# A quantised convolution with two layer norms: norm scales made in one ScalarE operation, a doubling moved to ScalarE, and one copy put ahead of the normalisations

## Chip, cores and metric

One NeuronCore of a Trainium2 chip. The metric is the device time of one execution in microseconds (us), median over runs. Engines are named as the profile does: PE (TensorE, matrix products), PEld (its weight loads), DVE (VectorE), ACT (ScalarE), POOL (GpSimd) and SP (SyncE, which issues the transfers).

## What is computed

The input `x` has 16 images of 128 channels, 64 by 64. The first half of the layer is a layer norm over channels, an 8-bit quantiser ("dac"), a cubic, and three 3x3 convolutions whose outputs are quantised to integers, clipped ("adc") and combined as 4, 2 and 1. The second half is a layer norm over channels again, a 128x128 product, a batch norm over all tokens, and a recurrence over the 4,096 tokens of an image. Cut to what matters:

```python
v = jnp.round(jnp.clip(ln_c(x) * input_factor, -1, 1) * 127) / 127 * 0.6
fv = patches(v) + 0.1 * patches(v) ** 3
outs = [conv(fv, (g_pos - g_neg)[i]) for i in range(3)]
mem = adc(outs[2]) + adc(outs[0]) * 4 + adc(outs[1]) * 2 + adc(outs[2]) * 1
x = x + mem * output_factor + bias
t = tokens(x)
wx = batchnorm(ln_t(t) @ W.T)
y[n] = sigmoid(wx[n] + y[n - 1] @ V.T)
out = from_tokens(t + y)
```

Since set 2 is counted twice, the sum is 2 * (2 * R0 + R1 + R2) with R0, R1, R2 the clipped integers of the sets 0, 2 and 1 in the kernel's order of sets (0, 2, 1), and the factor 2 outside lies in the output scale.

## The kernel before

**Two phases.** `phase1` does all up to the batch norm's statistics, in 32 half images of 2 x 1,024 values per channel; `phase2` runs the recurrence. The change touches `phase1` alone. The names of the profile are those of the code: `arena` is one large buffer that holds most working arrays.

**Steps.** Each engine runs its own list of instructions, written out by hand, and the engines meet only at semaphores (`st.wait` against a count). A list goes by steps `g0` from -3 to 33, of which the steps 2 to 25 are a loop of six rounds with four steps each; every engine has that loop. A step works at several places of a pipeline at once: it *prepares* half image g0+3 (layer norm, quantiser), *transforms* half image g0+2, *convolves* half image g0, and does the *tail* of half image g0-1 (output scale, residual, second layer norm, product with W).

**PE in a step.** There are 18 convolution units (3 sets i with 6 components c; 9 matmuls of 512 columns each), and between them, at places `j` = 0, 2, 4, ... 16, small groups: `transpose_q` (L991, quantised tokens into `ln_bank`), `transpose_t` (L1006, tail values into `ln_bank`), `times_w` (L1013, the product with W into `w_bank`) and `transpose_w` (L1019, back, in the same `w_bank`). The tail has four units u: `times_w(u)`, then ACT's `w_normalise(u)` (L553) out of `w_bank`, then `transpose_w(u)` into it, then ACT's `copy_wx(u)` (L564) out of it into `wx_buf`. There is one `w_bank`, so `times_w(u+1)` waits for `copy_wx(u)`. In one step `times_w(2)` stands at j = 14, ahead of components 2 and 3 of the last set. `ln_bank` is shared too: `transpose_t(0)` (j = 4) and `transpose_t(2)` (j = 12) wait for `cubic` (L766), DVE's reading of `transpose_q`'s result.

**The prepare part.** For h = 0, 1: DVE takes statistics (`stats_x`, `means_x`), ACT the square root (`std_x`, L482), DVE in `reciprocal_x` the reciprocal, the scale (times `input_factor` and 127, L747) and the shift -mean x scale (`nm_x`, L750), ACT in `normalise` (L489) eight times scale and shift on 128 columns into 16-bit integers, DVE clips them (`dac_clip`, L757), PE transposes, ACT squares (L497) and DVE makes the cubic.

**The convolution's end.** For each set: `copy_m1` and `copy_m3` (L528, L534) on ACT; `sums_12`, `sums_34` (L804), `middle_rows`, `outer_rows` (L825) and `adc_clip` (L830) on DVE. After two sets, `sum_two` (L837) makes 2 * R0 + R1, and `sum_last` (L844) adds R2 in the next step. Then ACT's `scale_out` (L545) and POOL's `residual` (L372) follow.

**What sets the order.** Each engine's order is the order of the calls in its `step`. On ACT, the middle of a step reads: `copy_m1(1)`, `high_parts(0)`, `copy_wx(0)`, `copy_m3(1)`, `std_t(1)`, `w_normalise(1)`, `square` of half image g0+3, `high_parts(1)`, `std_x(1)`, `normalise(1)`, `copy_wx(1)`, `copy_m1(2)`, `high_parts(2)`, `four_times`, `std_t(2)`. A wait of one call holds all that stand behind it on that engine.

Of the kernel before, what the change touches and what calls it, by code (L numbers as in the profile page):

```python
# [24 lines left out]
IMAGES, CH, SIDE = 16, 128, 64  # L25
# [56 lines left out]
def phase1(nc, x, x_tok, g_pos, g_neg, bias, input_factor, output_factor, w_ffn_t, gamma, beta,  # L82
           t_dram, wx_dram, bn_sums, gamma_col, beta_col, windows):
    f32, f16, i16, i32 = mybir.dt.float32, mybir.dt.float16, mybir.dt.int16, mybir.dt.int32
    ALU, ACT, AX = mybir.AluOpType, mybir.ActivationFunctionType, mybir.AxisListType
# [23 lines left out]
    TOKS = HALF // CH  # L109

    ctx = ExitStack()
    with ctx:
        def sb(name, shape, dt=f32):
            return ctx.enter_context(nc.sbuf_tensor(name, shape, dt))
# [12 lines left out]
        def parts(words):  # L127
# [41 lines left out]
        st_x = sb("st_x", [CH, TOKS, 6])  # L169
        mv_x = sb("mv_x", [CH, TOKS, 2])  # L170
        sd_x = sb("sd_x", [CH, TOKS])
        rs_x = sb("rs_x", [CH, TOKS])
        nm_x = sb("nm_x", [CH, TOKS])
        st_t = sb("st_t", [CH, 2, 4, 6])
        mv_t = sb("mv_t", [CH, UNITS, 4, 2])
        sd_t = sb("sd_t", [CH, UNITS, 4])
# [22 lines left out]
            q_ready tT_ready wT_ready wC_ready conv_done  # L199
            m1_copied m3_copied scaled std_ready x_normed squared quad_ready twice_ready hi_ready stdT_ready  # L200
            w_normed wx_copied
            x_stats rs_ready nm_ready dac_ready wide_ready m2_used d34_ready s34_ready m34_used m05_used clipped
            summed_two summed t_stats rsT_ready bn_ready
            var_ready varT_ready c_ready a_ready v_ready lo_ready t_ready
            t_stored0 t_stored1 wx_stored0 wx_stored1""".split()
# [249 lines left out]
        def _(act):  # L455
# [29 lines left out]
            def normalise(st, h):  # L485
                st.wait(act, "nm_ready", 2, 6 + h + 1)
                st.wait(act, "dac_ready", 2, 6 + h)
                for k in range(TOKS):
                    last = nc.scalar.activation(q_int[:, tile_cols(k)], x_tok_buf[:, h, tile_cols(k)], ACT.Identity,  # L489
                                                bias=nm_x[:, k:k + 1], scale=rs_x[:, k:k + 1])  # L490
                last.then_inc(s["x_normed"], 1)

            def square(st, lead, h):
# [37 lines left out]
            def copy_m3(st, i):  # L531
                st.wait(act, "conv_done", 18, 6 * i + 3)
                st.wait(act, "s34_ready", 3, i)
                nc.scalar.activation(m3s[:, :], m3_bank[:, :], ACT.Copy, scale=back_col[:, 0:1])\  # L534
                    .then_inc(s["m3_copied"], 1)

            def scale_out(st, h):
                st.wait(act, "summed", 2, -2 + h + 1)
# [48 lines left out]
            def step(st):  # L587
                if st.g0 < 0:
                    first_step(st)
                    return  # L590
                if st.late:
                    w_normalise(st, 2, 3)
                if st.conv:
                    copy_m1(st, 0)
                if st.tail:
                    scale_out(st, 0)
                    scale_out(st, 1)
                if st.late:
                    copy_wx(st, 2, 3)
                if st.has(2):  # L600
                    square(st, 2, 1)
                if st.conv:
                    copy_m3(st, 0)
                if st.prep:
                    std_x(st, 0)
                    normalise(st, 0)
                if st.transform:
                    four_times(st, 2, 1)
                    twice(st)
                if st.tail:  # L610
                    std_t(st, 0)
                    w_normalise(st, 1, 0)
                if st.conv:
                    copy_m1(st, 1)
                if st.transform:
                    high_parts(st, 0)
                if st.tail:
                    copy_wx(st, 1, 0)
                if st.conv:
                    copy_m3(st, 1)  # L620
                if st.tail:
                    std_t(st, 1)
                    w_normalise(st, 1, 1)
                if st.prep:
                    square(st, 3, 0)
                if st.transform:
                    high_parts(st, 1)
                if st.prep:
                    std_x(st, 1)
                    normalise(st, 1)  # L630
                if st.tail:
                    copy_wx(st, 1, 1)
                if st.conv:
                    copy_m1(st, 2)
                if st.transform:
                    high_parts(st, 2)
                if st.prep:
                    four_times(st, 3, 0)
                if st.tail:
                    std_t(st, 2)  # L640
                    w_normalise(st, 1, 2)
                if st.conv:
                    copy_m3(st, 2)
                if st.tail:
                    copy_wx(st, 1, 2)
                    std_t(st, 3)
# [4 lines left out]
        def _(dve):  # L651
# [89 lines left out]
            def reciprocal_x(st, h):  # L741
                st.wait(dve, "std_ready", 2, 6 + h + 1)

                st.wait(dve, "x_normed", 2, 6 + h)
                nc.vector.reciprocal(rs_x[:, :], sd_x[:, :]).then_inc(s["rs_ready"], 1)
                st.wait(dve, "rs_ready", 4, 12 + 2 * h + 1)
                nc.vector.tensor_scalar(rs_x[:, :], rs_x[:, :], fac[:, 0:1], LEVELS, ALU.mult, ALU.mult)\  # L747
                    .then_inc(s["rs_ready"], 1)
                st.wait(dve, "rs_ready", 4, 12 + 2 * h + 2)
                nc.vector.scalar_tensor_tensor(out=nm_x[:, :], in0=mv_x[:, :, 0], scalar=-1.0, in1=rs_x[:, :],  # L750
                                               op0=ALU.mult, op1=ALU.mult).then_inc(s["nm_ready"], 1)

            def dac_clip(st, h):
# [78 lines left out]

            def sum_two(st):
                st.wait(dve, "clipped", 3, 2)

                st.wait(dve, "scaled", 2, 0)
                nc.vector.scalar_tensor_tensor(out=mem_int[:, :, :], in0=R[:, 0, :, :], scalar=2.0, in1=R[:, 1, :, :],  # L837
                                               op0=ALU.mult, op1=ALU.add).then_inc(s["summed_two"], 1)

            def sum_last(st, h):  # L840
                at = slice(h * TILE // 2, (h + 1) * TILE // 2)
# [4 lines left out]
            def first_step(st):  # L846
                if st.has(2):
                    cubic(st, 2, 1)
                stats_x(st, 0)
                await_x(st, 0)  # L850
                means_x()
                if st.g0 == -3:
                    dve.wait_ge(s["consts_loaded"], 16 * 6)
                    dve.wait_ge(s["zeroed"], 1)
                reciprocal_x(st, 0)
                stats_x(st, 1)
                await_x(st, 1)
                means_x()
                dac_clip(st, 0)
                if st.g0 == -2:  # L860
                    scales()
                    copy_wct()
                reciprocal_x(st, 1)
                cubic(st, 3, 0)
                if st.g0 == -2:
                    sum_taps()
                dac_clip(st, 1)
                if st.g0 == -3:
                    for tap in range(TAPS):
                        difference(tap)  # L870
                    for tap in range(TAPS):
                        largest(tap)
                if st.g0 == -1:
                    for c in HIGH_ORDER:
                        weights_low(c)
# [572 lines left out]
```

## Time and profile before

| | us |
|---|---|
| median of 3 runs (lowest, highest) | 1869.21 (1863.91, 1870.18) |
| the profiled execution: its own time | 1870.95 |
| the profiled execution: span of its instructions | 1869.2 |
| busy in the span: PE / DVE / ACT / POOL | 1637.3 / 1606.9 / 1117.6 / 1055.6 |
| first convolution matmul, last one (start) | 107.7, 1595.3 |

The span runs from the first to the last instruction of one execution. An engine is busy while one of its instructions runs; matmuls overlap in PE's pipeline and their ends are modelled, so PE counts as busy while any is under way. A number in brackets behind a row of the timeline is the idle time of the engine ahead of that row, and the instruction whose end is taken to have ended it. The clock column gives TensorE's granted clock as a share of 2.4 GHz.

### The profile page before, as it was taken

Reading aid. Unit: us, or ns where it says so; the run is one execution under the profiler, and the core shown is the slowest. Engines: PE = TensorE matmul, PEld = TensorE weight load, DVE = VectorE, ACT = ScalarE, POOL = GpSimd, SP = SyncE. Lnnn points to the kernel's source line nnn. Section 1 sums busy time; section 2 is a strip of 40 time slices with the busy share of each in tenths; the row PEclk is TensorE's granted clock in tenths of the full one; section 3 lists DMA queues with packets and bytes.
Section 4 is the critical chain, followed back from the end, with each engine's and each line's share of the span. In section 5 each row is a group of like instructions: output and inputs, shape, how many; then the busy total and the mean of one; then the engine's idle time right before and its main releaser. Section 6 shows DMA issues by size and latency. Waiting matters only on the chain. (4 is left out here: it accounts for less than half of the span.)

```text
span 1869.2 us, 31973 instructions
## 1 busy us (share of the span) xinstructions
PE 1637.3 (88%) x8898; PEld 953.7 (51%) x8898; DVE 1606.9 (86%) x4299; ACT 1117.6 (60%) x2509; POOL 1055.6 (56%) x683
## 2 busy tenths in 40 slices
PE   0069999999999999999999999999999999599984
PEld 0034555545554555455545554555555555488874
DVE  5679988989898999899989998999999877588874
ACT  3546655556565655566656665666666533389974
POOL 1866556666555655566656665666666621038667
PEclk9999999999999999999999999999999999799987
DMA  4002222222222222222222222222222225579998
GB/s 156 34 12 76 91 84 89 91 92 91 91 91 92 91 91 91 92 90 91 91 92 90 91 91 92 90 91 91 91 91 79 68 80 194 191 290 417 428 423 341
DMA packets 95129, 240.73 MB, mean 129 GB/s; under 512 B 5728, under 2 KB 72160, under 8 KB 88544
## 3 DMA queue, kind: packets, MB, share of 16 engines
q1 hardware_dynamic: 94944, 238.57, 35.1%
q8 instruction: 78, 1.28, 0.3%
q14 instruction: 107, 0.88, 0.1%
HBM read 137.89 MB, written 100.66 MB: 128 GB/s over the span
## 5 line engine op out<-in xcount | busy, mean ns | idle before, releaser
L1039 PE MATMUL m_bank<-arena,Uh 128*128 128x512 f16 x2304 | 735.7, 388 | 24.9 <-DVE Ul L704 24.5
L1039 PE MATMUL m_bank<-arena,Ul 128*128 128x512 f16 x1152 | 445.6, 387 | 0.0
L372 POOL TENSOR_TENSOR arena<-arena 128x1024 f32<-128x1024 f32 x64 | 150.0, 2366 | 434.3 <-ACT arena L545 434.3
L1039 PEld LDWEIGHTS m_bank<-arena,Uh 128*128 128x128 f16 x2304 | 225.3, 98 | 295.2 <-issue 39.7
L1039 PE MATMUL end_bank<-arena,Uh 128*128 128x512 f16 x1152 | 363.7, 383 | 0.0
L422 POOL TENSOR_TENSOR arena<-arena 128x544 f16<-128x544 f32 x192 | 243.9, 1293 | 184.4 <-ACT arena L522 184.4
L489 ACT ACTIVATE arena<-arena,nm_x,rs_x 128x128 int16<-128x128 f32 x512 | 203.9, 480 | 182.6 <-DVE nm_x L750 182.6
L415 POOL TENSOR_TENSOR arena<-arena 128x544 f32<-128x544 f32 x192 | 260.8, 1385 | 5.5 <-POOL arena L397 1.0
L1388 PE MATMUL zp<-y_w,vt 128*128 128x128 f32 x1152 | 201.6, 325 | 25.8 <-ACT y_w L1279 12.7
L1039 PE MATMUL end_bank<-arena,Ul 128*128 128x512 f16 x576 | 220.7, 383 | 0.0
L1279 ACT ACTIVATE y_w<-z,shift 128x128 f32<-128x128 f32 x576 | 191.4, 394 | 26.8 <-POOL arena L1258 9.6
L1258 POOL TENSOR_TENSOR arena<-arena,y_w 128x2048 f32<-128x2048 f32 x32 | 145.1, 4550 | 106.7 <-ACT y_w L1279 94.0
L1388 PEld LDWEIGHTS zp<-y_w,vt 128*128 128x128 f32 x1152 | 176.4, 200 | 51.2 <-ACT y_w L1279 34.7
L553 ACT ACTIVATE wn<-w_bank,rs_t 128x128 f32<-128x128 f32 x512 | 145.9, 368 | 77.0 <-DVE rs_t L782 45.3
L1013 PE MATMUL w_bank<-wct,arena 128*128 128x128 f32 x1024 | 141.9, 283 | 51.9 <-ACT wx_buf L564 51.9
L397 POOL TENSOR_TENSOR arena<-arena 128x544 f32<-128x544 f32 x128 | 169.7, 1349 | 17.2 <-ACT arena L506 17.2
L1039 PEld LDWEIGHTS end_bank<-arena,Uh 128*128 128x128 f16 x1152 | 111.6, 97 | 131.4 <-issue 1.0
L1013 PEld LDWEIGHTS w_bank<-wct,arena 128*128 128x128 f32 x1024 | 134.3, 195 | 83.1 <-ACT wx_buf L564 66.8
L1039 PEld LDWEIGHTS m_bank<-arena,Ul 128*128 128x128 f16 x1152 | 113.2, 98 | 123.3 <-issue 6.1
L522 ACT ACTIVATE arena<-arena 128x1088 f16<-128x1088 f32 x96 | 107.3, 1118 | 90.2 <-POOL arena L415 90.2
L477 ACT ACTIVATE sd_t<-mv_t,eps_col 128x4 f32<-128x4 f32 x128 | 37.8, 295 | 193.9 <-DVE mv_t L738 193.9
L1316 DVE SCALAR_TENSOR_TENSOR z<-arena,scale,zp 128x128 f32<-128x128 f32 x384 | 120.1, 347 | 26.4 <-PE zp L1388 11.2
(94 smaller groups left out, 2601.5 us busy)
## 6 DMA issues: line engine op xcount, KB each, us to landing
arena<-in_x_tok SPq DMA_DIRECT2D x64, 512.0 KB, 4.2
arena<-in_x SPq DMA_DIRECT2D x64, 512.0 KB, 5.7
t_scratch<-arena SPq DMA_DIRECT2D x64, 512.0 KB, 4.6
wx_scratch<-wx_buf SPq DMA_DIRECT2D x64, 512.0 KB, 3.2
out<-arena SPq DMA_DIRECT2D x16, 2048.0 KB, 17.7
arena<-t_scratch SPq DMA_DIRECT2D x15, 2048.0 KB, 14.9
wx_w<-wx_scratch SPq DMA_DIRECT2D x6, 2048.0 KB, 18.1
arena<-wx_scratch SPq DMA_DIRECT2D x6, 2048.0 KB, 14.4
```

What stands on the lines that cost most here:

```text
L372: nc.gpsimd.tensor_tensor(t_buf[:, h, :], t_buf[:, h, :], x_buf[:, h, :], ALU.add)\
L397: nc.gpsimd.tensor_tensor(a_diff[:, at, :], w[:, 16 * n + 2:16 * n + 18, :], a_diff[:, at, :], ALU.subtract).then_inc(s["a_ready"], 1)
L415: nc.gpsimd.tensor_tensor(out_, in0, in1, op).then_inc(s["v_ready"], 1)
L422: nc.gpsimd.tensor_tensor(L[image][:, plane(st), c], v[:, c % 4], H[image][:, plane(st), c], ALU.subtract).then_inc(s["lo_ready"], 1)
L489: last = nc.scalar.activation(q_int[:, tile_cols(k)], x_tok_buf[:, h, tile_cols(k)], ACT.Identity, bias=nm_x[:, k:k + 1], scale=rs_x[:, k: ...
L553: last = nc.scalar.activation(wn[:, u % 2, k, :], w_bank[:, tile_cols(k)], ACT.Copy, scale=rs_t[:, u, k:k + 1])
L1013: last = nc.tensor.matmul(w_bank[:, tile_cols(k)], t_cols(u, k), wct[:, :], start=True, stop=True)
L1039: last = nc.tensor.matmul(out_, weights[:, c, g, tap, :], moving[place], start=(n == 0), stop=(n == 3 * TAPS - 1))
L1258: last = nc.gpsimd.tensor_tensor(tt, tt, yy, ALU.add)
L1279: nc.scalar.activation(y_w[:, slot, g * GI:(g + 1) * GI, jj, :], z[:, g, jj % 2, :, :], ACT.Sigmoid, bias=shift[:, 0:1]).then_inc(y_ready[ ...
L1316: nc.vector.scalar_tensor_tensor(out=z[:, g, jj % 2, :, :], in0=wx[:, g * GI:(g + 1) * GI, jj, :], scalar=scale[:, 0:1], in1=cols(zp[g][jj ...
L1388: nc.tensor.matmul(cols(zp[g][jj % 2]), vt[:, :], prev_y(slot, jj, g), start=True, stop=True)\
```

## The change

Three edits, all in `phase1`. (1) DVE no longer multiplies the reciprocal by `input_factor` x 127; reciprocal and -mean x reciprocal lie side by side in `rn_x`, and ACT multiplies both at once by a constant column `fac_in` into `rn_in`, waits for that, and normalises with it. DVE's next reciprocal then waits for that operation rather than for the normalisation's end. (2) A new ACT call `double` multiplies R0 by 2 in place, ahead of `copy_m3(1)`; `sum_two` waits for it and is a plain addition. (3) On ACT `square` stands ahead of `w_normalise(1)`, and `copy_wx(1)` ahead of `normalise(1)`.

```diff
@@ normalise (ACT)
                 st.wait(act, "nm_ready", 2, 6 + h + 1)
                 st.wait(act, "dac_ready", 2, 6 + h)
+                nc.scalar.activation(rn_in[:, :, :], rn_x[:, :, :], ACT.Copy, scale=fac_in[:, 0:1]).then_inc(s["rn_ready"], 1)
+                st.wait(act, "rn_ready", 2, 6 + h + 1)
                 for k in range(TOKS):
                     last = nc.scalar.activation(q_int[:, tile_cols(k)], x_tok_buf[:, h, tile_cols(k)], ACT.Identity,
-                                                bias=nm_x[:, k:k + 1], scale=rs_x[:, k:k + 1])
+                                                bias=rn_in[:, 1, k:k + 1], scale=rn_in[:, 0, k:k + 1])
@@ new (ACT)
+            def double(st):
+                st.wait(act, "clipped", 3, 1)
+                nc.scalar.activation(R[:, 0, :, :], R[:, 0, :, :], ACT.Copy, scale=2.0).then_inc(s["doubled"], 1)
@@ step (ACT)
                 if st.conv:
+                    double(st)
                     copy_m3(st, 1)
                 if st.tail:
                     std_t(st, 1)
+                if st.prep:
+                    square(st, 3, 0)
+                if st.tail:
                     w_normalise(st, 1, 1)
-                if st.prep:
-                    square(st, 3, 0)
                 if st.transform:
                     high_parts(st, 1)
                 if st.prep:
                     std_x(st, 1)
+                if st.tail:
+                    copy_wx(st, 1, 1)
+                if st.prep:
                     normalise(st, 1)
-                if st.tail:
-                    copy_wx(st, 1, 1)
@@ reciprocal_x (DVE)
-                st.wait(dve, "x_normed", 2, 6 + h)
-                nc.vector.reciprocal(rs_x[:, :], sd_x[:, :]).then_inc(s["rs_ready"], 1)
-                st.wait(dve, "rs_ready", 4, 12 + 2 * h + 1)
-                nc.vector.tensor_scalar(rs_x[:, :], rs_x[:, :], fac[:, 0:1], LEVELS, ALU.mult, ALU.mult)\
-                    .then_inc(s["rs_ready"], 1)
-                st.wait(dve, "rs_ready", 4, 12 + 2 * h + 2)
-                nc.vector.scalar_tensor_tensor(out=nm_x[:, :], in0=mv_x[:, :, 0], scalar=-1.0, in1=rs_x[:, :],
+                st.wait(dve, "rn_ready", 2, 6 + h)
+                nc.vector.reciprocal(rn_x[:, 0, :], sd_x[:, :]).then_inc(s["rs_ready"], 1)
+                st.wait(dve, "rs_ready", 2, 6 + h + 1)
+                nc.vector.scalar_tensor_tensor(out=rn_x[:, 1, :], in0=mv_x[:, :, 0], scalar=-1.0, in1=rn_x[:, 0, :],
                                                op0=ALU.mult, op1=ALU.mult).then_inc(s["nm_ready"], 1)
@@ sum_two (DVE)
                 st.wait(dve, "clipped", 3, 2)
+                st.wait(dve, "doubled", 1, 1)
                 st.wait(dve, "scaled", 2, 0)
-                nc.vector.scalar_tensor_tensor(out=mem_int[:, :, :], in0=R[:, 0, :, :], scalar=2.0, in1=R[:, 1, :, :],
-                                               op0=ALU.mult, op1=ALU.add).then_inc(s["summed_two"], 1)
+                nc.vector.tensor_tensor(mem_int[:, :, :], R[:, 0, :, :], R[:, 1, :, :], ALU.add)\
+                    .then_inc(s["summed_two"], 1)
```

The order of instructions shows it at three places. Line numbers differ between the two programs (`copy_wx` is L564 before and L573 in the change, `copy_m3` L534 and L538, `std_t` L477 and L479, `w_normalise` L553 and L562, `square` L497 and L501, `high_parts` L522 and L526, `normalise` L489 and L493, `copy_m1` L528 and L532).

ACT, middle of a step, from `high_parts(0)` to `std_t(1)`, before and in the change:

```order
L522 ACTIVATE arena<-arena 128x1088
L564 ACTIVATE wx_buf<-w_bank 128x512
L253 REGISTER_ALU
L534 ACTIVATE m3s<-m_bank,back_col 128x512
L253 REGISTER_ALU
L477 ACTIVATE sd_t<-mv_t,eps_col 128x4
```
```order
L526 ACTIVATE arena<-arena 128x1088
L573 ACTIVATE wx_buf<-w_bank 128x512
L544 ACTIVATE R<-R 128x2048
L255 REGISTER_ALU
L538 ACTIVATE m3s<-m_bank,back_col 128x512
L255 REGISTER_ALU
L479 ACTIVATE sd_t<-mv_t,eps_col 128x4
```

The doubling of 2,048 values per channel (L544) stands between `copy_wx(0)` and `copy_m3(1)`.

ACT, right behind that, from `w_normalise(1)` or `square` to `copy_m1(2)`, before and in the change:

```order
L553 ACTIVATE wn<-w_bank,rs_t 128x128 x4
L497 ACTIVATE arena<-ln_bank 128x1024
L253 REGISTER_ALU
L522 ACTIVATE arena<-arena 128x1088
L253 REGISTER_ALU
L482 ACTIVATE sd_x<-mv_x,eps_col 128x8
L489 ACTIVATE arena<-arena,nm_x,rs_x 128x128 x8
L564 ACTIVATE wx_buf<-w_bank 128x512
L253 REGISTER_ALU x2
L528 ACTIVATE m1s<-m_bank,back_col 128x512
```
```order
L501 ACTIVATE arena<-ln_bank 128x1024
L562 ACTIVATE wn<-w_bank,rs_t 128x128 x4
L255 REGISTER_ALU
L526 ACTIVATE arena<-arena 128x1088
L255 REGISTER_ALU
L484 ACTIVATE sd_x<-mv_x,eps_col 128x8
L573 ACTIVATE wx_buf<-w_bank 128x512
L490 ACTIVATE rn_in<-rn_x,fac_in 128x16
L493 ACTIVATE arena<-arena,rn_in 128x128 x8
L255 REGISTER_ALU x2
L532 ACTIVATE m1s<-m_bank,back_col 128x512
```

`copy_wx(1)` has moved from behind the eight normalisations to ahead of them, `square` from behind `w_normalise(1)` to ahead of it, and the scaling of 16 numbers (L490) is new.

DVE, second half of a step, from `reciprocal_x(1)` to `sum_two`, before and in the change:

```order
L745 RECIPROCAL rs_x<-sd_x 128x8
L253 REGISTER_ALU
L747 TENSOR_SCALAR rs_x<-rs_x,fac 128x8
L253 REGISTER_ALU
L750 SCALAR_TENSOR_TENSOR nm_x<-mv_x,rs_x 128x8
L253 REGISTER_ALU
L825 SCALAR_TENSOR_TENSOR R<-end_bank,back_col,ends 128x1024
L830 TENSOR_SCALAR R<-R 128x2048
L253 REGISTER_ALU
L775 BN_STATS st_t<-ln_bank 128x6 x4
L253 REGISTER_ALU
L837 SCALAR_TENSOR_TENSOR mem_int<-R 128x2048
```
```order
L757 RECIPROCAL rn_x<-sd_x 128x8
L759 SCALAR_TENSOR_TENSOR rn_x<-mv_x,rn_x 128x8
L255 REGISTER_ALU
L834 SCALAR_TENSOR_TENSOR R<-end_bank,back_col,ends 128x1024
L839 TENSOR_SCALAR R<-R 128x2048
L255 REGISTER_ALU
L784 BN_STATS st_t<-ln_bank 128x6 x4
L255 REGISTER_ALU x2
L847 TENSOR_TENSOR mem_int<-R 128x2048
```

One small operation is gone, and the sum of two sets has turned from a scalar_tensor_tensor into a tensor_tensor of the same size.

## Rows read from the trace of the kernel before

**Rows 1.** Two loop rounds of four steps (columns: busy per engine, clock, DMA):

```profile
588.83:779.76 190.93, 179.78 (x968) 96.82 (x969) 172.08 (x460) 113.76 (x240) 112.52 (x81) 0.98 0.27 89
779.76:967.50 187.74, 176.59 (x968) 95.76 (x969) 172.06 (x460) 113.54 (x240) 112.51 (x81) 1.00 0.27 91
```

**Rows 2.** Waits of PE, whole span (total us, times, longest):

```profile
PE w_bank L1013 <- ACT wx_buf L564: 51.9, 30, 2.0
...
PE ln_bank L1006 <- DVE arena L766: 20.6, 13, 2.7
```

**Rows 3.** PE timeline: start, length, instruction, idle before and releaser:

```profile
779.76 0.63 PE L1006 MATMUL ln_bank<-ident,arena 128*128 128x128 f32 x4 [2.69 <-DVE arena L766]
...
806.41 1.16 PE L1013 MATMUL w_bank<-wct,arena 128*128 128x128 f32 x8 [1.98 <-ACT wx_buf L564]
...
816.23 1.05 PE L1013 MATMUL w_bank<-wct,arena 128*128 128x128 f32 x8
...
825.94 0.60 PE L1006 MATMUL ln_bank<-ident,arena 128*128 128x128 f32 x4
...
845.37 0.60 PE L1019 MATMUL w_bank<-ident,wn 128*128 128x128 f32 x4
...
852.39 1.16 PE L1013 MATMUL w_bank<-wct,arena 128*128 128x128 f32 x8 [1.98 <-ACT wx_buf L564]
```

**Rows 4.** ACT timeline of the same steps:

```profile
802.69 3.19 ACT L489 ACTIVATE arena<-arena,nm_x,rs_x 128x128 int16<-128x128 f32 x8 [3.19 <-DVE nm_x L750]
805.78 0.57 ACT L564 ACTIVATE wx_buf<-w_bank 128x512 f32<-128x512 f32 x1
...
837.68 1.12 ACT L522 ACTIVATE arena<-arena 128x1088 f16<-128x1088 f32 x1 [2.51 <-POOL arena L415]
838.70 0.58 ACT L564 ACTIVATE wx_buf<-w_bank 128x512 f32<-128x512 f32 x1
...
840.74 0.30 ACT L477 ACTIVATE sd_t<-mv_t,eps_col 128x4 f32<-128x4 f32 x1 [0.89 <-DVE mv_t L738]
841.91 1.14 ACT L553 ACTIVATE wn<-w_bank,rs_t 128x128 f32<-128x128 f32 x4 [0.88 <-DVE rs_t L782]
842.93 1.04 ACT L497 ACTIVATE arena<-ln_bank 128x1024 f32<-128x1024 f16 x1
```

**Rows 5.** Clock ahead of, in and behind one slow stretch (columns as in rows 1):

```profile
657.00:662.50 5.50, 3.52 (x21) 1.89 (x19) 5.26 (x11) 4.75 (x11) 0.00 (x0) 1.00 0.02 6
662.50:666.20 3.70, 3.70 (x12) 1.36 (x10) 3.15 (x10) 2.89 (x8) 2.65 (x2) 0.55 0.82 275
```

**Rows 6.** Clock of the two parts of phase 1 (columns as in rows 1):

```profile
150.00:725.00 575.00, 542.19 (x2900) 290.92 (x2899) 519.38 (x1382) 340.95 (x719) 337.34 (x240) 0.98 0.27 88
725.00:1590.00 865.00, 825.23 (x4510) 448.10 (x4509) 781.16 (x2042) 501.90 (x1062) 486.78 (x344) 1.00 0.28 95
```

**Rows 7.** Groups by form, 400 to 1400 us (busy us, mean ns, idle before):

```profile
L506 ACT ACTIVATE arena<-arena 128x1088 f32<-128x1088 f32 x43 | 47.3, 1099 | 0.0
...
L545 ACT ACTIVATE arena<-mem_int,bias_col,so_col 128x512 f32<-128x512 int16 x84 | 61.6, 805 | 8.6 <-DVE mem_int L844 7.5
...
L844 DVE TENSOR_TENSOR mem_int<-mem_int,R 128x1024 int16<-128x1024 int16 x42 | 27.2, 688 | 2.5
```

**Rows 8.** DVE timeline of the steps of rows 3:

```profile
802.49 0.17 DVE L750 SCALAR_TENSOR_TENSOR nm_x<-mv_x,rs_x 128x8 f32<-128x8 f32 x1
...
805.60 2.29 DVE L837 SCALAR_TENSOR_TENSOR mem_int<-R 128x2048 int16<-128x2048 int16 x1
...
811.58 0.76 DVE L804 SCALAR_TENSOR_TENSOR m_bank<-m_bank,minus_col,m3s 128x512 f32<-128x512 f32 x1 [0.60 <-PE m_bank L1039]
...
825.85 0.69 DVE L747 TENSOR_SCALAR rs_x<-rs_x,fac 128x8 f32<-128x8 f32 x1
826.57 1.27 DVE L750 SCALAR_TENSOR_TENSOR nm_x<-mv_x,rs_x 128x8 f32<-128x8 f32 x1
...
844.45 1.22 DVE L766 SCALAR_TENSOR_TENSOR arena<-arena,ln_bank 128x1024 f32<-128x1024 f32 x1 [1.26 <-POOL arena L415]
```

**Rows 9.** POOL timeline of the same step:

```profile
821.81 4.70 POOL L372 TENSOR_TENSOR arena<-arena 128x1024 f32<-128x1024 f32 x2 [11.06 <-ACT arena L545]
826.44 2.70 POOL L389 TENSOR_TENSOR arena<-arena 128x544 f32<-128x544 f32 x2
```

More of the change, by code:

```diff
@@ L171, in phase1 @@
         sd_x = sb("sd_x", [CH, TOKS])
-        rs_x = sb("rs_x", [CH, TOKS])
-        nm_x = sb("nm_x", [CH, TOKS])
+        rn_x = sb("rn_x", [CH, 2, TOKS])
+        rn_in = sb("rn_in", [CH, 2, TOKS])
+        fac_in = sb("fac_in", [CH, 1])
         st_t = sb("st_t", [CH, 2, 4, 6])
@@ L201, in phase1 @@
             w_normed wx_copied
-            x_stats rs_ready nm_ready dac_ready wide_ready m2_used d34_ready s34_ready m34_used m05_used clipped
+            x_stats rs_ready nm_ready rn_ready dac_ready wide_ready m2_used d34_ready s34_ready m34_used m05_used clipped doubled
             summed_two summed t_stats rsT_ready bn_ready
@@ L622, in step @@
                     std_t(st, 1)
-                    w_normalise(st, 1, 1)
                 if st.prep:
                     square(st, 3, 0)
+                if st.tail:
+                    w_normalise(st, 1, 1)
                 if st.transform:
@@ L629, in step @@
                     std_x(st, 1)
-                    normalise(st, 1)
                 if st.tail:
                     copy_wx(st, 1, 1)
+                if st.prep:
+                    normalise(st, 1)
                 if st.conv:
@@ L854, in first_step @@
                     dve.wait_ge(s["zeroed"], 1)
+                    nc.vector.tensor_scalar(fac_in[:, :], fac[:, 0:1], LEVELS, None, ALU.mult)
                 reciprocal_x(st, 0)
```

## Prediction

> **What bounds the kernel now.** I read the table of stretches first, for two loop rounds of four steps each [rows 1]. PE is busy 176.59 of 187.74 us in the quiet round, 94%, and DVE 172.06, 92%; ACT and POOL have 40% to spare. So PE sets the pace of phase 1, DVE is close behind, and what can be won is PE's idle time, 11.15 us a round. The list of PE's waits says where that is [rows 2]: 51.9 us at the product with W, waiting for ACT's copy out of `w_bank`, and 20.6 us at `transpose_t`, waiting for DVE's cubic. The timeline shows the first wait once in every step, 1.98 us, at 806.41 and again at 852.39, so a step is 45.98 us long and about 44 without it [rows 3]. ACT's timeline shows its cause: the copy `copy_wx(1)` (805.78) stands behind `normalise(1)` (802.69), which itself waited 3.19 us for DVE's shift `nm_x` [rows 4]. PE has long done its part by then: the data lay in `w_bank` since `transpose_w(1)`, which in the next step is the row at 845.37, 7.0 us ahead of 852.39 [rows 3].
>
> The wait has a second price. Right behind one of them PE's granted clock is 0.55 for 3.7 us, and 12 matrix instructions run there instead of 22 or so; the stretch ahead held 1.98 us of idle PE (5.50 less 3.52) [rows 5]. 0.55 is the lower level, 1.2 GHz, for most of that stretch. The mean clock is 0.98 from 150 to 725 us and 1.00 after that [rows 6], and the round with falls lasts 190.93 us instead of 187.74 [rows 1].
>
> **The change part by part.**
>
> *The copy ahead of the normalisations.* `copy_wx(1)` no longer waits for `nm_x`. It then follows `transpose_w(1)`, which ends at 845.37 + 0.60 = 845.97 [rows 3], and takes 0.57 [rows 4]: done by 846.6 if ACT is free. PE comes to `times_w(2)` at 852.39 - 1.98 = 850.41, so there are 3.8 us in hand, and the wait goes. It is worth its idle time, 51.9 us [rows 2], and the slower start behind it: the first group takes 1.16 instead of 1.05 us [rows 3], 0.11 x 27 = 3.0, for the 27 steps 2 to 28, which hold both a preparation and a full tail. Together 54.9 us.
>
> *The doubling on ACT.* No row shows it. The nearest is a plain Copy from SBUF to SBUF, 1,099 ns for 1,088 values, so 2.07 us for 2,048; the other end is the 16-bit row with a bias, 805 ns for 512, so 3.22 us [rows 7]. I take 2.07, the row of the same operation. It starts when `copy_wx(0)` ends, 838.70 + 0.58 = 839.28, and ends at 841.35. `copy_m3(1)` ended at 840.74 - 0.89 = 839.85, so it takes 0.57 and now ends at 841.9; `std_t(1)`, 0.30, ends at 842.2 instead of 841.04 [rows 4]. The 0.89 of idle time ahead of it thus covers some of the doubling, and 1.2 us remain. `square` now comes first and ends at 843.25 instead of 843.97; `w_normalise(1)` ends at 844.4 instead of 843.05, still 1.0 us ahead of its user at 845.37. `high_parts(1)` (1.12) and `std_x(1)` (0.3) fill ACT to about 845.8, so the copy starts at 845.97.
>
> *What waits for that on DVE.* `std_t(1)` holds DVE's reciprocal and, behind it, `sums_34(1)`, about 842.3 to 843.7 (two operations of 0.76, overlapping a little). Cubic of half image g0+3 stood idle 1.26 us until 844.45 [rows 8]; with `square` done at 843.25 it starts at 843.7, 0.7 us earlier. That also ends the small waits of `transpose_t(2)` on it: of the 20.6 us [rows 2], six starts of a round at up to 2.69 [rows 3] make 16, and 4.6 us are left for these. The 2.69 itself belongs to the first step of a round, at `transpose_t(0)`, where nothing is changed, and stays.
>
> *The scale in one operation.* DVE loses the multiplication. In the first half it took 0.69, and `nm_x` behind it 1.27 instead of 0.17 [rows 8]; both ended with a POOL operation, 821.81 + 4.70 = 826.51 and 826.44 + 2.70 / 2 = 827.79 [rows 9]. Now `nm_x` stands where the multiplication stood and ends some 1.2 us sooner. In the second half about 0.25 is saved. ACT pays one small operation, about 0.30 like `std_t` [rows 4], and 0.05 for its own semaphore. So `normalise(0)` starts about 0.9 earlier and `normalise(1)`, with cubic's 0.7, 0.6 earlier: 802.69 + 45.98 - 0.6 = 848.05.
>
> *The sum of two sets.* The plain 16-bit sum takes 688 ns for 1,024 values [rows 7], so 1.38 us at most for 2,048 against 2.29 [rows 8]. The 0.9 us hides what is left of ACT's lateness at `std_t(2)`.
>
> *The closest race.* DVE's `sums_34(2)` stood ready at 811.58 - 0.60 = 810.98, 8.3 us behind `normalise(1)`, and waited for PE [rows 4, 8]. Without the copy in between (0.5) it is 7.8 behind 848.05: 855.85. PE, freed of its wait, delivers at 811.58 + 45.98 - 2.09 = 855.47. DVE comes 0.4 late, where it was 0.6 early. Downstream, `transpose_t(0)` at 825.94 had 0.3 us in hand over cubic (825.62, one reciprocal ahead of the row at 825.85) [rows 3, 8]. So 0.1 us a step comes back as a new wait: 27 x 0.1 = 2.7. From below it is 0, from above 1.2 (see the rivals).
>
> *Clock.* With the waits gone the falls behind them go: (1 - 0.98) x 575 = 11.5 us [rows 6]. Between 0 and 11.5 I take all of it, since a round keeps its 2.69 wait and still shows 1.00 [rows 1, 3].
>
> *Outside the loop.* Six halves are normalised before the first convolution; each pays 0.35 and saves 0.2: 1.0 us. Phase 2 is untouched.
>
> **Sum.** 54.9 + 4.6 + 11.5 - 2.7 - 1.0 = 67.3 us. Against the profiled execution's own 1870.95 this gives 1803.7; the median of the runs shown is 1.7 lower, so **1802**.
>
> The Trainium skill has a rule against the doubling: "ScalarE: Activation LUTs", Rules for kernel authors, says that multiplications belong on VectorE, which is faster per element. The rows agree on the size, 2.29 us of one engine becoming 2.07 + 1.38 of two. What the rule would make of the sum, with 2.07 x 32 steps = 66 us on the path, is 1868; by the rows 0.89 of it lies in idle time and the rest ahead of slack, and the sum stays 1802.
>
> **Rivals.**
>
> *A new wait takes a part of the old one's place.* `nm_x` of the second half had POOL idle, 0.17. It now comes about a microsecond sooner, where POOL may be at `low_parts(1)`, and can cost 1.27 as in the first half [rows 8]. Or the doubling takes 3.22, 1.15 more. Either makes DVE 1.1 us later in the race above, and `transpose_t(0)` waits that much more: 27 x 1.1 = 30, so 1832 less the little counted already: 1829. For it: the slack is only 0.3. Against it: DVE has 2.3 us of work less per step (1.2 + 0.25 + 0.9), and POOL's own chain starts earlier as well.
>
> The rule behind the first of these is in the Trainium skill, "SBUF — State Buffer", Who interferes with whom: a VectorE instruction with two SBUF inputs is fully blocked by a GpSimd one that reads SBUF and came first. The trace agrees, 0.17 against 1.27.
>
> *The clock still falls.* The 2.69 us waits at each round's start stay; if falls come behind those, up to 11.5 us come back: 1813. Against it speaks the quiet round at 1.00. [...]
>
> *No change.* The doubling lies wholly on the path, 66 us, and eats the gain: about 1868.
>
> *Slower.* ACT, DVE and POOL form a loop of their own: `scale_out`, residual, `high_parts(0)`, doubling, `sums_34(1)`, cubic, `nm_x`, `normalise(1)`, `sums_34(2)`, `scale_out`. By the race it now needs 44.0 us. If the doubling takes 3.22 (+1.15) and `nm_x` waits for a whole POOL operation of 4.70 / 2 = 2.35 [rows 9], it needs 47.5, 1.5 more than today's 45.98: 1870.95 + 27 x 1.5 = 1911. It decides once the loop gets 2 us longer than I reckon. Both bad ends at once are unlikely.
>
> **Numbers.** Forecast 0.62, partial new wait 0.20, clock 0.08, no change 0.05, slower 0.05. The range starts at 1790: 1802 less 2.7 and 1.0 if neither new cost comes, less another 2.7 if one start of a round is spared its wait, less 5.3 for runs that lie as low as the lowest shown (1863.91). It ends at 1832, behind the partial rival and the clock's. 0.3%, 5.6 us, is about what a measurement can tell from no change: faster 0.90, same 0.05, slower 0.05.
>
> **What would show it.** Right: PE's wait at the product with W falls from 51.9 to under 5 us; the clock from 150 us to phase 1's end is 1.00; `nm_x` of the first half is under 0.8 us; `sum_two` takes 1.2 to 1.4, the doubling about 2.1; a quiet round lasts 178 to 180 us. Wrong: a wait of over 0.5 us in every step at `transpose_t(0)` or `transpose_w(1)`, a doubling near 3.2, or DVE's waits for ACT's `std_t` growing until PE waits for DVE.

## Result, and the profile after the change

The changed kernel takes 1812.39 us (median of 4 runs, 1810.26 to 1814.25); the kernel before takes 1869.70 (4 runs). The ratio is 0.9696, 95% interval 0.9667 to 0.9724: 3% faster, inside the forecast range, 10 us above the forecast 1802. The profiled execution took 1810.26 us, span 1808.5, 60.7 less than the one before.

Where it went can be read from three stretches of the two spans. Up to the first convolution matmul: 107.7 us before, 105.5 after. The convolution stretch, from the start of its first matmul to the start of its last: 1487.6 before, 1426.5 after, 61.1 less. The rest: 273.8 before, 276.5 after. So the gain lies where PE works on the convolutions. PE's waits of the changed kernel (total us, times, longest), the lines that answer to [rows 2]:

```profile
PE ln_bank L1017 <- DVE arena L775: 19.3, 10, 3.2
...
PE w_bank L1024 <- ACT wx_buf L573: 0.2, 1, 0.2
```

The wait at the product with W has gone from 51.9 us to 0.2. The wait for the cubic is nearly unchanged, but its make-up is not: five of the ten are the starts of loop rounds, 2.7 to 3.2 us each, and the small ones inside a round are gone; the other five lie ahead of the first jump back or behind the last.

One round, with the columns of [rows 1], and the stretches ahead of and behind the wait at its start:

```profile
559.20:739.90 180.70, 177.54 (x968) 96.35 (x969) 166.16 (x452) 123.43 (x252) 112.00 (x81) 0.99 0.28 94
```
```profile
555.00:559.10 4.10, 1.29 (x6) 0.39 (x4) 3.69 (x15) 3.56 (x6) 3.93 (x2) 1.00 0.25 83
559.20:562.70 3.50, 3.50 (x11) 1.80 (x12) 3.27 (x8) 2.77 (x8) 3.50 (x4) 0.53 0.98 294
562.70:566.00 3.30, 3.30 (x21) 1.93 (x19) 3.30 (x11) 2.58 (x5) 3.30 (x3) 1.00 1.11 379
```

A round lasts 180.70 us where it lasted 187.74 or 190.93 [rows 1]. DVE has 5.9 us less to do in it, ACT 9.9 more. The wait of 2.81 us in the row from 555.00 (4.10 less 1.29) is followed by a fall of the clock to 0.53 for 3.5 us, with 11 matrix instructions where the next 3.3 us hold 21. All five such round starts of this trace are followed by a fall. Before, seven of eight falls stood behind waits at the product with W [rows 5].

An ordinary step of the changed kernel on ACT (start, length, instruction, idle before):

```profile
616.07 1.12 ACT L526 ACTIVATE arena<-arena 128x1088 f16<-128x1088 f32 x1 [3.10 <-POOL arena L417]
617.08 0.58 ACT L573 ACTIVATE wx_buf<-w_bank 128x512 f32<-128x512 f32 x1
617.56 1.90 ACT L544 ACTIVATE R<-R 128x2048 int16<-128x2048 int16 x1
619.36 0.68 ACT L538 ACTIVATE m3s<-m_bank,back_col 128x512 f32<-128x512 f32 x1
619.93 0.29 ACT L479 ACTIVATE sd_t<-mv_t,eps_col 128x4 f32<-128x4 f32 x1
620.37 1.02 ACT L501 ACTIVATE arena<-ln_bank 128x1024 f32<-128x1024 f16 x1
621.29 1.14 ACT L562 ACTIVATE wn<-w_bank,rs_t 128x128 f32<-128x128 f32 x4
...
624.77 0.60 ACT L573 ACTIVATE wx_buf<-w_bank 128x512 f32<-128x512 f32 x1 [1.16 <-PE w_bank L1030]
626.21 0.31 ACT L490 ACTIVATE rn_in<-rn_x,fac_in 128x16 f32<-128x16 f32 x1 [0.84 <-DVE rn_x L759]
626.55 3.19 ACT L493 ACTIVATE arena<-arena,rn_in 128x128 int16<-128x128 f32 x8
```

The doubling takes 1.90 us, the scaling 0.31. `copy_wx(1)` at 624.77 now waits for PE alone and is done before the normalisations begin. `square` at 620.37 follows the doubling with hardly a gap, as in the forecast's walk.

DVE in the same step:

```profile
604.68 0.67 DVE L759 SCALAR_TENSOR_TENSOR rn_x<-mv_x,rn_x 128x8 f32<-128x8 f32 x1
...
621.75 1.21 DVE L775 SCALAR_TENSOR_TENSOR arena<-arena,ln_bank 128x1024 f32<-128x1024 f32 x1
...
625.50 0.68 DVE L759 SCALAR_TENSOR_TENSOR rn_x<-mv_x,rn_x 128x8 f32<-128x8 f32 x1
...
629.11 1.23 DVE L847 TENSOR_TENSOR mem_int<-R 128x2048 int16<-128x2048 int16 x1 [0.21 <-DVE st_t L784]
...
632.53 0.18 DVE L791 RECIPROCAL rs_t<-sd_t 128x4 f32<-128x4 f32 x1 [1.33 <-ACT sd_t L479]
632.62 0.42 DVE L766 TENSOR_SCALAR arena<-arena 128x1024 f16<-128x1024 int16 x1
...
634.56 0.76 DVE L813 SCALAR_TENSOR_TENSOR m_bank<-m_bank,minus_col,m3s 128x512 f32<-128x512 f32 x1 [0.20 <-ACT m3s L538]
```

The shift of the first half takes 0.67 where multiplication and shift took 0.69 and 1.27 [rows 8]; that of the second half 0.68 where it took 0.17. The sum of two sets takes 1.23 instead of 2.29. Two waits are new or longer: 1.33 us for `std_t(2)`, and 0.20 at `sums_34(2)` for ACT's `copy_m3`. Before, DVE waited there for PE [rows 8].

### The profile page after: what moved, and what is told of

It is laid out like the page before. It is cut to its first block and busy times, and to the rows that moved or that the text cites. A ratio compares the mean times of both kernels' runs of the same rounds, so it can differ in the third digit from the quotient of the medians.

```text
span 1808.5 us, 31936 instructions
## 1 busy us (share of the span) xinstructions
PE 1629.8 (90%) x8898; PEld 953.7 (53%) x8898; DVE 1555.8 (86%) x4236; ACT 1195.8 (66%) x2605; POOL 1052.5 (58%) x683
## 5 line engine op out<-in xcount | busy, mean ns | idle before, releaser
L1050 PE MATMUL m_bank<-arena,Uh 128*128 128x512 f16 x2304 | 726.7, 383 | 25.1 <-DVE Ul L716 24.5
L1050 PEld LDWEIGHTS m_bank<-arena,Uh 128*128 128x128 f16 x2304 | 223.3, 97 | 289.1 <-issue 28.6
L1050 PE MATMUL end_bank<-arena,Uh 128*128 128x512 f16 x1152 | 367.5, 387 | 0.0
L493 ACT ACTIVATE arena<-arena,rn_in 128x128 int16<-128x128 f32 x512 | 203.9, 480 | 2.1
L562 ACT ACTIVATE wn<-w_bank,rs_t 128x128 f32<-128x128 f32 x512 | 145.8, 369 | 52.2 <-DVE rs_t L791 24.3
L526 ACT ACTIVATE arena<-arena 128x1088 f16<-128x1088 f32 x96 | 107.2, 1117 | 102.5 <-POOL arena L417 102.5
L479 ACT ACTIVATE sd_t<-mv_t,eps_col 128x4 f32<-128x4 f32 x128 | 37.3, 291 | 164.0 <-DVE mv_t L750 163.2
```

The costliest lines, as they stand in the source:

```text
L562: last = nc.scalar.activation(wn[:, u % 2, k, :], w_bank[:, tile_cols(k)], ACT.Copy, scale=rs_t[:, u, k:k + 1])
L1050: last = nc.tensor.matmul(out_, weights[:, c, g, tap, :], moving[place], start=(n == 0), stop=(n == 3 * TAPS - 1))
```

## The experiments

Eleven kernels were run, in three groups (`e1` to `e4`, `e5` to `e8`, `e9` to `e11`). The kernel before ran beside each group and gave medians of 1875.6, 1869.8 and 1877.7 us, single runs between 1865.5 and 1887.3. Medians of different groups that lie less than about 8 us apart are therefore not compared; the convolution stretches of the traces are, with their falls of the clock. A trace is one execution; where single steps are compared below, the steps inside a round of that kernel lie within 0.2 us of each other.

### The order alone, and the rest alone

The theory to test (A): the time was lost where PE waited for the copy, and the other edits only keep a race from being lost. The rival (B): DVE, 92% busy, set the pace, and its lighter work made the gain.

`e1_order_only`, the kernel before with the third edit:

```diff
+                    square(st, 3, 0)
                     w_normalise(st, 1, 1)
-                    square(st, 3, 0)
...
+                    copy_wx(st, 1, 1)
                     normalise(st, 1)
-                    copy_wx(st, 1, 1)
```

> The kernel before, with only the order of ScalarE's calls changed (square ahead of w_normalise(1), copy_wx(1) ahead of normalise(1)); the scale stays on VectorE and sum_two keeps its doubling. Theory A (the time was lost where TensorE waited for the copy behind the normalisations): TensorE's wait at the product with W falls from 51.9 to under 5 us, and most of the gain is there, 1815 to 1835 us; what is missing shows as a wait of transpose_t for the cubic, as VectorE has 2.3 us more per step. Rival B (VectorE, 92% busy, sets the pace, and its lighter work made the gain): 1855 us or more.

Measured: 1822.61 us, ratio 0.9728 (0.9668 to 0.9787). PE's waits there:

```profile
PE ln_bank L1008 <- DVE arena L768: 17.5, 8, 3.0
PE w_bank L1021 <- ACT wn L553: 17.5, 30, 1.6
...
PE w_bank L1015 <- ACT wx_buf L564: 0.2, 1, 0.2
```

The wait at the product is gone with the order alone, as A has it. What is missing to 1812 shows, but not where it was expected: as 17.5 us of waits of `transpose_w` for ACT's `w_normalise`, half a microsecond each (7.3 in all in the change), not of `transpose_t` for the cubic.

`e2_scale_double_only`, the changed kernel with the third edit undone:

```diff
-                    square(st, 3, 0)
                     w_normalise(st, 1, 1)
+                    square(st, 3, 0)
...
-                    copy_wx(st, 1, 1)
                     normalise(st, 1)
+                    copy_wx(st, 1, 1)
```

> The changed kernel with ScalarE's old order (normalise(1) ahead of copy_wx(1), w_normalise(1) ahead of square), so only the scale in one operation and the doubling on ScalarE are left of the change. Theory A: TensorE's wait at the product with W stays, 45 us or more in all, and the time is 1860 to 1885 us, the upper end if the doubling's 1.9 us lies on the way to normalise(1). Rival B: 1840 us or less.

Measured: 1842.26 us, ratio 0.9832 (0.9773 to 0.9891). Neither theory had this: 33 us less than the kernel before in its group (27 less than 1869.70) with the wait still in place.

```profile
598.36 1.16 PE L1022 MATMUL w_bank<-wct,arena 128*128 128x128 f32 x8 [1.57 <-ACT wx_buf L573]
...
608.17 1.05 PE L1022 MATMUL w_bank<-wct,arena 128*128 128x128 f32 x8
...
643.72 1.16 PE L1022 MATMUL w_bank<-wct,arena 128*128 128x128 f32 x8 [1.39 <-ACT wx_buf L573]
```
```profile
629.11 1.11 ACT L526 ACTIVATE arena<-arena 128x1088 f16<-128x1088 f32 x1 [2.97 <-POOL arena L417]
...
633.51 1.14 ACT L562 ACTIVATE wn<-w_bank,rs_t 128x128 f32<-128x128 f32 x4 [0.24 <-DVE rs_t L789]
```

A step is 643.72 - 598.36 = 45.36 us, 0.62 less than 45.98 [rows 3], and the wait is shorter by as much. So the old wait was the slack of a loop through ACT, DVE and POOL that closes at `copy_wx(1)`, and each thing that shortens the loop shortens it. Two places are to be seen. `high_parts(0)` starts 629.11 - 608.17 = 20.94 us after the step's first product; before it was 837.68 - 816.23 = 21.45 [rows 3, 4]. And `w_normalise(1)` follows `high_parts(0)` by 4.40 us, before by 4.23: the doubling's 1.9 us lies there, and 1.7 of it is hidden, since ACT idled 0.89 ahead of `std_t(1)` and 0.88 ahead of `w_normalise(1)` [rows 4].

### Which of the other two edits it is

The new theory (A2): the scale shortens the loop by about half a microsecond, the doubling does nothing. Four kernels complete the table of the three edits. `e5_no_double` and `e9_scale_only` are the changed kernel and `e2` with

```diff
-                    double(st)
...
-                st.wait(dve, "doubled", 1, 1)
-                nc.vector.tensor_tensor(mem_int[:, :, :], R[:, 0, :, :], R[:, 1, :, :], ALU.add)\
+                nc.vector.scalar_tensor_tensor(out=mem_int[:, :, :], in0=R[:, 0, :, :], scalar=2.0, in1=R[:, 1, :, :],
+                                               op0=ALU.mult, op1=ALU.add)\
```

and `e6_no_scale` and `e10_double_only` are the same two kernels with the old `reciprocal_x` and `normalise`:

```diff
-                nc.scalar.activation(rn_in[:, :, :], rn_x[:, :, :], ACT.Copy, scale=fac_in[:, 0:1]).then_inc(s["rn_ready"], 1)
...
-                                                bias=rn_in[:, 1, k:k + 1], scale=rn_in[:, 0, k:k + 1])
+                                                bias=nm_x[:, k:k + 1], scale=rs_x[:, k:k + 1])
```

> The changed kernel without the doubling on ScalarE: sum_two is again the scalar_tensor_tensor of 2.29 us, the order and the scale in one operation stay. Theory A2 (the doubling and the plain sum change nothing, since both lie beside waits: ScalarE's 1.9 us ahead of std_t(1), where VectorE is the later one, and VectorE's 1.1 us ahead of its 1.33 us wait for std_t(2)): 1807 to 1818 us, like the change. Rival (the doubling's move is a real part of the gain): 1822 us or more; rival (it costs, by ScalarE's 1.9 us): 1800 us or less.

> The changed kernel with the scale back on VectorE (reciprocal, multiplication, shift) and normalise reading it directly; the order and the doubling stay. Theory A2 (the scale in one operation shortens the loop of ScalarE, VectorE and GpSimd by about 0.5 us a step, because nm_x of the first half waits for one GpSimd operation instead of two): 1818 to 1830 us, like the kernel with the order alone. Rival (the scale is worth nothing, the doubling is): 1807 to 1815 us.

> The kernel before with the scale in one ScalarE operation alone: old order, sum_two still the scalar_tensor_tensor with its doubling. Theory A2 (of the 27 us that scale and doubling gave without the new order, all is the scale's: it shortens the loop that holds copy_wx(1)): 1838 to 1848 us, TensorE's wait at the product with W near 40 us as with both. Rival (the doubling gave a part of it): 1855 us or more.

> The kernel before with the doubling on ScalarE alone: old order, old scale. Theory A2 (the doubling is only load: 1.9 us ahead of std_t(1), of which 0.9 us each of two idle times hides the most, and VectorE's shorter sum lies ahead of a wait): 1866 to 1885 us, the wait at the product with W 52 us or more. Rival (VectorE's 1.1 us less per step is worth something by itself): 1858 us or less.

| edits | median us | ratio to before (interval) | convolution stretch us | falls in it | rest behind it us |
|---|---|---|---|---|---|
| none | 1869.70 | 1 | 1487.6 | 8 | 273.8 |
| doubling (`e10`) | 1872.97 | 0.9972 (0.9950 to 0.9994) | 1475.6 | 8 | 284.6 |
| scale (`e9`) | 1840.13 | 0.9794 (0.9760 to 0.9829) | 1455.6 | 2 | 274.0 |
| scale, doubling (`e2`) | 1842.26 | 0.9832 (0.9773 to 0.9891) | 1457.5 | 2 | 276.9 |
| order (`e1`) | 1822.61 | 0.9728 (0.9668 to 0.9787) | 1435.7 | 3 | 276.6 |
| order, doubling (`e6`) | 1830.68 | 0.9791 (0.9764 to 0.9818) | 1437.6 | 5 | 284.6 |
| order, scale (`e5`) | 1812.19 | 0.9691 (0.9666 to 0.9717) | 1427.0 | 4 | 276.9 |
| all three (the change) | 1812.39 | 0.9696 (0.9667 to 0.9724) | 1426.5 | 5 | 276.5 |

Each ratio is to the kernel before as it ran in the same group; the last three columns are of one trace each. By the stretches the order is worth 51.9 us alone and 28.6 beside the scale, the scale 32.0 alone and 8.7 beside the order, and both 60.6. So scale and order work on the same loop, and their gains do not add.

The doubling gains next to nothing in the time: 0.3% alone (`e10`), nothing beside the other edits. Beside the scale its stretches are 1.9 us longer and 0.5 shorter, too little to tell. But that it does nothing, as A2 has it, is not so under the old order: in `e10` the wait at the product fell where 52 us or more were expected,

```profile
PE w_bank L1021 <- ACT wx_buf L570: 45.6, 29, 2.0
```

and the stretch is 12.0 us shorter, with as many falls as before. The rest, where no edit is, took 284.6 us, 10.8 more than before, and ate most of that. The rest of `e6`, the other kernel with the doubling and without the scale, took 284.6 us too; in the other eleven traces it is between 273.8 and 277.6. So the 8 us by which `e6` lies above `e1`, just above what was expected, come from there and not from the doubling's work in the stretch. Why these two take longer behind the stretch stays open.

### The place of square

`e3_square_back`, the changed kernel with `square` behind `w_normalise(1)`:

```diff
-                    square(st, 3, 0)
                     w_normalise(st, 1, 1)
+                    square(st, 3, 0)
```

> The changed kernel with square put back behind w_normalise(1); copy_wx(1) stays ahead of normalise(1). Theory A with the close race as reckoned: the cubic starts about 0.8 us later, so normalise(1) and sums_34(2) too, and as VectorE is already at the edge there, transpose_t(0) waits about 0.8 us in each of 27 steps: 1828 to 1840 us. If the place of square does not matter: 1808 to 1816 us.

Measured: 1817.62 us, ratio 0.9701 (0.9643 to 0.9759). That lies between the two expectations, 5 us above the change. The trace says more: its convolution stretch is 1434.3 us, 7.8 more than the change's, though it has two falls of the clock and the change has five. At about 1.6 us a fall [rows 1] the place of `square` is worth some 12 us. PE's waits of `transpose_w` for `w_normalise` are 16.5 us in 31 here, 7.3 in the change. The race was lost by less than expected, and at another place.

### What is left: the rounds and the race

`e4_unrolled` writes the six rounds out as 24 steps on every engine:

```diff
-            with eng.Fori(0, LOOPS) as i:
-                for g in range(LOOP0, LOOP0 + 4):
-                    step(Step(g, i))
+            for g in range(LOOP0, LOOP0 + 4 * LOOPS):
+                step(Step(g))
```

> The changed kernel with the six loop rounds of phase 1 written out as 24 single steps, on every engine; the work and its order are the same. Theory A (what is left of TensorE's idle time, 2.7 to 3.2 us at the start of each round, comes from the engines' jump back, and each clock fall to 1.2 GHz follows such a wait): the waits and the five falls are gone, 5 x (2.9 + 1.7) = 23 us less, 1785 to 1793 us. Rival: the wait comes from the steps' own pattern of four, or the longer program is fetched no faster: 1808 to 1816 us with the waits still there, or scattered.

Measured: 1800.76 us, ratio 0.9611 (0.9554 to 0.9668), 12 us less than the change where 19 to 27 were expected. The long waits at the rounds' starts and all clock falls of phase 1 are gone, but 20 us of waits for the cubic stay, now 0.64 us in every step:

```profile
602.59 0.63 PE L1016 MATMUL ln_bank<-ident,arena 128*128 128x128 f32 x4 [0.64 <-DVE arena L774]
```
```profile
630.39 0.18 DVE L790 RECIPROCAL rs_t<-sd_t 128x4 f32<-128x4 f32 x1 [1.50 <-ACT sd_t L478]
630.49 1.47 DVE L765 TENSOR_SCALAR arena<-arena 128x1024 f16<-128x1024 int16 x1
...
633.19 0.74 DVE L812 SCALAR_TENSOR_TENSOR m_bank<-m_bank,minus_col,m3s 128x512 f32<-128x512 f32 x1
```

Here DVE waits 1.50 us for `std_t(2)`, and `dac_clip` (L765) behind it takes 1.47 where it took 0.42 in the change, so that `sums_34(2)` follows the reciprocal by 2.80 us instead of 2.03. That is the race of the forecast, lost in every step. `e7_unrolled_std_first` and `e8_std_first` are the unrolled kernel and the changed kernel with `std_t(2)` one place further ahead on ACT:

```diff
+                    std_t(st, 2)
                 if st.prep:
                     four_times(st, 3, 0)
                 if st.tail:
-                    std_t(st, 2)
                     w_normalise(st, 1, 2)
```

> The unrolled kernel with one more step of order: on ScalarE std_t(2) stands ahead of four_times instead of behind it. Theory A2 (the unrolled kernel's wait of 0.64 us at transpose_t(0) in every step is the race: std_t(2) releases VectorE's reciprocal 1.5 us late, and dac_clip, sums_12(2) and sums_34(2) stand behind it): VectorE's wait for std_t(2) goes, TensorE's waits at transpose_t for the cubic fall from 19.8 to under 5 us, 1780 to 1790 us. Rival (the wait comes from VectorE's longer list or from GpSimd's port, not from std_t): 1796 us or more.

> The changed kernel with its loop, and std_t(2) ahead of four_times on ScalarE. Theory A2: the race is then won in ordinary steps, worth 0.2 to 0.3 us in each of 27, while the 2.7 to 3.2 us at each round's start and the clock falls behind them stay: 1802 to 1809 us. Rival (the round's start is a lost race too, and goes): 1790 to 1798 us.

Measured: `e7` 1777.06 us, ratio 0.9514 (0.9488 to 0.9540); `e8` 1796.56, ratio 0.9617 (0.9591 to 0.9643). PE's waits of `e7`, DVE at `std_t(2)`, and the convolution stretch (columns as in [rows 1]):

```profile
PE ln_bank L1017 <- DVE arena L775: 1.7, 1, 1.7
PE w_bank L1024 <- ACT wx_buf L572: 0.2, 1, 0.2
```
```profile
619.71 0.18 DVE L791 RECIPROCAL rs_t<-sd_t 128x4 f32<-128x4 f32 x1 [0.51 <-ACT sd_t L478]
619.80 1.27 DVE L766 TENSOR_SCALAR arena<-arena 128x1024 f16<-128x1024 int16 x1
```
```profile
107.00:1500.00 1393.00, 1390.53 (x7636) 761.65 (x7634) 1314.24 (x3451) 933.34 (x1908) 843.75 (x602) 1.00 0.28 96
```

PE is busy for 1390.5 of 1393.0 us at a clock of 1.00: in this stretch nothing is left but its own work. `dac_clip` still takes 1.27 us, so it was the late signal and not that operation's length that had to go.

`e8` gained 16 us on the change where 3 to 10 were expected. A part is the race. A step inside a round, from one product with W to the next, in the change and in `e8`:

```profile
628.98 1.05 PE L1024 MATMUL w_bank<-wct,arena 128*128 128x128 f32 x8
...
673.01 1.05 PE L1024 MATMUL w_bank<-wct,arena 128*128 128x128 f32 x8
```
```profile
625.68 1.05 PE L1025 MATMUL w_bank<-wct,arena 128*128 128x128 f32 x8
...
669.37 1.05 PE L1025 MATMUL w_bank<-wct,arena 128*128 128x128 f32 x8
```

That is 44.03 against 43.69 us: the race cost the change 0.34 us in a step, 9 us in 27, in gaps too short to show among PE's waits. The other part is the clock. Two rounds of `e8`, the first without a fall, the second with one, and the waits that they start with:

```profile
557.67 0.63 PE L1018 MATMUL ln_bank<-ident,arena 128*128 128x128 f32 x4 [2.58 <-DVE arena L776]
...
735.53 0.63 PE L1018 MATMUL ln_bank<-ident,arena 128*128 128x128 f32 x4 [2.71 <-DVE arena L776]
```
```profile
557.67:735.53 177.86, 175.14 (x969) 95.97 (x969) 169.42 (x452) 122.67 (x252) 111.74 (x81) 1.00 0.29 96
735.53:914.95 179.42, 176.70 (x969) 96.57 (x969) 169.56 (x453) 122.85 (x252) 111.78 (x81) 0.99 0.29 95
```

The fall makes the round 1.56 us longer. The round starts keep their 2.6 to 2.9 us in `e8`, as expected, so they belong to the loop's jump. But only one of five is followed by a fall, where it was five of five in the change; four falls fewer are the other 6 us or so. What decides whether a wait brings a fall stays open.

`e11_best_no_double` is `e7` without the doubling (the edit of `e5`):

> The unrolled kernel with std_t(2) ahead of four_times, without the doubling on ScalarE. There VectorE waits 0.51 us for std_t(2) and then meets TensorE within 0.1 us at sums_34(2), so theory A2 has 1.06 us more of sum_two make it about 0.5 us late; 0.3 of slack downstream leave 0.2 us a step: 1780 to 1786 us, with small waits at transpose_t for the cubic. Rival (the doubling is worth nothing here too): 1775 to 1779 us.

Measured: 1781.41 us, ratio 0.9480 (0.9446 to 0.9514). The medians of `e11` and `e7` come from different groups and lie 4.4 us apart, which by itself says nothing, and the ratios stand the other way round (0.9514 and 0.9480). The traces decide. A step of PE and `sums_34(2)` of DVE in it, in `e7` and in `e11`:

```profile
617.40 1.05 PE L1024 MATMUL w_bank<-wct,arena 128*128 128x128 f32 x8
...
661.05 1.05 PE L1024 MATMUL w_bank<-wct,arena 128*128 128x128 f32 x8
```
```profile
622.47 0.76 DVE L813 SCALAR_TENSOR_TENSOR m_bank<-m_bank,minus_col,m3s 128x512 f32<-128x512 f32 x1
```
```profile
617.05 1.05 PE L1022 MATMUL w_bank<-wct,arena 128*128 128x128 f32 x8
...
660.87 1.05 PE L1022 MATMUL w_bank<-wct,arena 128*128 128x128 f32 x8
```
```profile
622.56 0.76 DVE L812 SCALAR_TENSOR_TENSOR m_bank<-m_bank,minus_col,m3s 128x512 f32<-128x512 f32 x1 [0.33 <-ACT m3s L537]
```

`sums_34(2)` comes 5.51 us behind the product where it came 5.07, so 0.44 late, and a step takes 43.82 instead of 43.65. The convolution stretch is 1395.5 us against 1391.3, 4.2 more, without a fall in either. That is what A2 expected, though its sign was not: the waits for the cubic are 0.6 us in all. So in the best version, where nothing else holds PE up, the doubling on ACT is worth about 4 us.

## Why the prediction was right, point by point

*The copy ahead of the normalisations* was the main term, 54.9 us, and went as forecast: the wait fell to 0.2 us, with the order alone (`e1`).

*The small waits for the cubic* inside a round are gone, as forecast (4.6 us). The starts of rounds were to stay, but they wait longer, 2.7 to 3.2 us where it was up to 2.69, so that PE's waits there fell only from 20.6 to 19.3.

*The doubling* took 1.90 us, reckoned 2.07, the plain sum 1.23 (at most 1.38). That the path hardly feels them in the change is shown by `e5`. The forecast let `w_normalise(1)` come 1.3 us later, because it subtracted only the first of two idle times; `e2`, where `square` stands behind it as before, shows 0.17.

*The scale.* The forecast gave it 1.2 us on DVE in the first half, and this was so, but gave the time no gain for it, only slack for the race. `e9` has a convolution stretch 32.0 us shorter with the old order, because the loop that ends at `copy_wx(1)` got 0.7 us shorter per step and its waits no longer bring falls (the two falls of `e9` stand at starts of rounds; before, seven stood behind these waits). Under the new order that worth is mostly taken already: 8.7 us.

*The closest race* was called to the tenth, its price was not. PE's last matmul ahead of `sums_34(2)`:

```profile
633.62 0.39 PE L1050 MATMUL m_bank<-arena,Uh 128*128 128x512 f16 x1
```

It ends at 634.01, and DVE was free at 634.56 - 0.20 = 634.36: 0.35 us late, reckoned 0.4. ACT's `copy_m3` then held DVE for another 0.20, and the race cost 0.34 us in each step (`e8`) instead of 0.1, so 9 us instead of 2.7. On the other side a step without the product's wait and without the race takes 43.69 us in `e8`, 2.29 less than 45.98 [rows 3], where the forecast counted 2.09 (1.98 and 0.11); in 27 steps that is 5 us more gain than forecast. These two errors nearly cancel, which was luck.

*The partial rival* came true in part: the shift of the second half does meet POOL now, 0.68 instead of 0.17, and half of what it could have cost.

```profile
623.73 2.42 POOL L424 TENSOR_TENSOR arena<-arena 128x544 f16<-128x544 f32 x2
```

POOL's pair ends at 626.15, and the shift, 625.50 + 0.68 = 626.18, with it. "SBUF — State Buffer" of the Trainium skill, Who interferes with whom, gives the rule (two SBUF inputs of a VectorE instruction against a GpSimd one that reads SBUF); these 0.5 us agree with it.

*The clock term failed.* The step was: "Between 0 and 11.5 I take all of it, since a round keeps its 2.69 wait and still shows 1.00." That one kind of wait brought no fall in one round does not say that it brings none: in the changed kernel all five round starts did. The trace of the kernel before even has one, in the step ahead of the loop:

```profile
158.23 1.09 PE L1006 MATMUL ln_bank<-ident,arena 128*128 128x128 f32 x4 [2.71 <-DVE arena L766]
```
```profile
157.70:161.20 3.50, 2.97 (x10) 1.61 (x11) 3.43 (x6) 0.69 (x2) 3.50 (x3) 0.51 0.89 271
```

At (190.93 - 187.74) / 2 = 1.6 us a fall [rows 1] the five cost 8 us, which is most of the 10.4 between forecast and median, and the clock rival's 1813 is where the time came out. The two rounds of `e8` give the same price, 1.56. The forecast's own sign was missed by this and by the race: rounds last 180.5 to 180.9 us, not 178 to 180.

*The multiplication rule* ("ScalarE: Activation LUTs" of the Trainium skill, Rules for kernel authors: multiplications on VectorE) did not decide the time: moving the doubling against it cost nothing in the change (`e5`), and the 66 us of the rival that rests on it show in no run.

## What to carry to other kernels

When one engine's wait repeats in every step, look whether what it waits for stands behind an unrelated wait on its own engine: moving two calls gave 52 of the 61 us by which the convolution stretch became shorter, without a single instruction less. Then follow the whole loop that closes at that wait, since a saving anywhere on it counts until the loop is as short as the busiest engine's own work, and not after; gains of edits on the same loop do not add. Once the busiest engine has no wait left, look at the loop's jump and at single late signals: writing the rounds out and moving one square root gave another 35 us.

## What the runs showed of the hardware that was not expected

TensorE's clock fell to 1.2 GHz behind waits of 1.8 to 3.5 us, for about 3.5 us nearly each time, at a cost of about 1.6 us; but the same kind of wait, at the start of a round, had a fall five times of five in the change, once of five in `e8` and never of five in the kernel before. A jump back at a loop's end held DVE and ACT nearly 3 us each (2.85 and 2.73 at one round's end of the change), and PE waited 2.6 to 3.2 us behind it; with the rounds written out that was gone. And `dac_clip` of the second half took 1.47 us in the unrolled kernel where it took 0.42 in the change, with POOL at work beside it in both; it starts 1.24 us behind the start of POOL's pair there and 1.15 in the change.
